# Convolution taps that read PSUM, and 1 + exp(-|d|) written by ScalarE, in the prelude of a fused cross-attention and FFN kernel

## What was changed

The context is kept with three columns of zeros ahead of it, so a projection of 259 columns holds the three columns before the block as well. `xp` is now one group of 128 channels a round (four rounds for a block where there were two), and the taps read the PSUM bank at four offsets: ScalarE the first, VectorE the other three, each after the one before. The copy to `xin`, its edge and the items for them are gone; `u2` is a buffer of its own. A bank M is free once VectorE has made its last tap. In the softplus, ScalarE writes 1 + e to `tmp2` (for half of the block ahead of the logarithm, for the other half in a new item `spw`), and VectorE makes ((1+e) - 1) - e in one instruction where it had two, and subtracts it. All five lists of items are new.

```diff
     "PE": """
-        xp0/0 xp1/0 bdt/0 dl0/0 bc0/0 dl1/0 xp0/1 bc1/0 bc2/0 bc3/0 xp1/1 bdt/1 bc4/0 ws0/0 dl0/1 ws1/0 dl1/1 bc5/0 bc6/0
...
+        xp0/0 xp1/0 xp2/0 xp3/0 xp0/1 xp1/1 bdt/0 xp2/1 dl0/0 dl1/0 bc0/0 bc1/0 xp3/1 bc2/0 bc3/0 bdt/1 bc4/0 dl0/1 bc5/0
...
@@ -304,10 +307,9 @@
         fout = sb("fout", [P, 1])
 
 
-        ctx_sb = sb("ctx_sb", [P, KC, SEQ])
+        ctx_sb = sb("ctx_sb", [P, KC, SEQ + TAPS - 1])
         zst = sb("zst", [P, KD, DM])
-        xin = sb("xin", [P, KD, T + 4])
-        edge = sb("edge", [P, KD, TAPS - 1])
+        u2 = sb("u2", [P, KD, T])[:, :, :]
         delta, du = [sb(f"delta{i}", [P, KD, T]) for i in range(2)], sb("du", [P, KD, T])
         dBu = [sb(f"dBu{i}", [P, KD, T]) for i in range(3)]
         tmp1, lnw = sb("tmp1", [P, KD, T]), sb("lnw", [P, KD, T])
@@ -367,7 +369,7 @@
             return place[:, 0:cols], place[:, cols:2 * cols]
 
 
-        u2, qk = xin[:, :, 0:T], tmp1
+        qk = tmp1
         qT = qk[:, 0:2, :].rearrange("p a b -> p (a b)")
         kT = qk[:, 2:4, :].rearrange("p a b -> p (a b)")
         gated = a[:, :, :].rearrange("p t n -> p (t n)").rearrange("p (c n) -> p c n", c=KD)
@@ -402,13 +404,13 @@
 
         bdt_read, m16_ready, stack_act, abs_ready, e_ready, lnw_ready, t_u, tz_ready, dA_ready, tanh_ready, ph_ready = sems(
             "bdt_read m16_ready stack_act abs_ready e_ready lnw_ready t_u tz_ready dA_ready tanh_ready ph_ready")
-        edge_kept, tap_ready, wvo_copied, abs_done, aexp, a_ready, c_ready, d_ready, acc0_ready, carried, z_step = sems(
-            "edge_kept tap_ready wvo_copied abs_done aexp a_ready c_ready d_ready acc0_ready carried z_step")
-        h_high, d_high, z_rooted = sems("h_high d_high z_rooted")
+        ctx_zeroed, tap_ready, wvo_copied, abs_done, aexp, a_ready, c_ready, d_ready, acc0_ready, carried, z_step = sems(
+            "ctx_zeroed tap_ready wvo_copied abs_done aexp a_ready c_ready d_ready acc0_ready carried z_step")
+        h_high, d_high, z_rooted, w_ready, corr_ready = sems("h_high d_high z_rooted w_ready corr_ready")
         w_high = sems("w_high0 w_high1 w_high2")
 
-        dve_step, xin_edge, xc_ready, u_ready, stack_dve, delta_ready, du_ready, mx_ready, p_norm, zn_ready = sems(
-            "dve_step xin_edge xc_ready u_ready stack_dve delta_ready du_ready mx_ready p_norm zn_ready")
+        dve_step, u_ready, stack_dve, delta_ready, du_ready, mx_ready, p_norm, zn_ready = sems(
+            "dve_step u_ready stack_dve delta_ready du_ready mx_ready p_norm zn_ready")
         scan_done, hc_ready, z_var, prep_dve, tern_done, tstat_ready, hs_ready, mask_ready, r_done = sems(
             "scan_done hc_ready z_var prep_dve tern_done tstat_ready hs_ready mask_ready r_done")
         wmax_ready, wdiag_ready, wsc_ready = sems("wmax_ready wdiag_ready wsc_ready")
@@ -471,8 +473,8 @@
                     elif kind == "ctxload":
                         if s:
                             round_done(sp, "k", 0, 2 * s - 1)
-                            round_done(sp, "xp", 1, 2 * s - 1)
-                        sp.dma_start(ctx_sb[:, :, :], ctxT[s, :, :].rearrange("(c p) l -> p c l", p=P))\
+                            round_done(sp, "xp", KD - 1, 2 * s - 1)
+                        sp.dma_start(ctx_sb[:, :, TAPS - 1:], ctxT[s, :, :].rearrange("(c p) l -> p c l", p=P))\
                             .then_inc(ctx_loaded, 16)
                     elif kind == "zload":
                         if s:
@@ -538,12 +540,12 @@
                     if kind == "xp":
                         if s == 0:
                             pe.wait_ge(w_first, 4 * 16)
+                            pe.wait_ge(ctx_zeroed, 1)
                         pe.wait_ge(ctx_loaded, 16 * (b + 1))
-                        for c in range(2):
-                            e = 2 * n + c
-                            for d in range(KC):
-                                last = nc.tensor.matmul(M2[:, c, :], inproj[:, d, e * P:(e + 1) * P],
-                                                        ctx_sb[:, d, half * T:half * T + T], start=(d == 0), stop=(d == KC - 1))
+                        for d in range(KC):
+                            last = nc.tensor.matmul(M[:, 0:T + TAPS - 1], inproj[:, d, n * P:(n + 1) * P],
+                                                    ctx_sb[:, d, half * T:(half + 1) * T + TAPS - 1],
+                                                    start=(d == 0), stop=(d == KC - 1))
                         last.then_inc(misc_ready, 1)
                     elif kind == "bdt":
                         pe.wait_ge(u_ready, s + 1)
@@ -615,7 +617,8 @@
                         pe.wait_ge(ctx_loaded, 16 * (b + 1))
                         w = wq_sb if kind == "q" else wk_sb
                         for d in range(KC):
-                            last = nc.tensor.matmul(M[:, :], w[:, d, :], ctx_sb[:, d, :], start=(d == 0), stop=(d == KC - 1))
+                            last = nc.tensor.matmul(M[:, :], w[:, d, :], ctx_sb[:, d, TAPS - 1:], start=(d == 0),
+                                                    stop=(d == KC - 1))
                         last.then_inc(misc_ready, 1)
                     elif kind == "e":
                         round_read(pe, "q", 0, s)
@@ -723,30 +726,19 @@
                     bank, M, M2, M4 = misc(kind, n, s)
                     if kind in ROUNDS and (kind, n) != ("bdt", 2) and kind not in ("e",):
                         round_done(act, kind, n, s)
-                    if kind == "xp":
-                        if s:
-                            act.wait_ge(du_ready, s)
-                            act.wait_ge(xin_edge, s)
-                            act.wait_ge(acc0_ready, s)
-                        if half == 0:
-                            nc.scalar.activation(edge[:, 2 * n:2 * n + 2, :], M2[:, :, T - TAPS + 1:], ACT.Copy)\
-                                .then_inc(edge_kept, 1)
-                        nc.scalar.activation(xin[:, 2 * n:2 * n + 2, TAPS - 1:TAPS - 1 + T], M2, ACT.Copy)\
-                            .then_inc(misc_free[bank], 1)
-                    elif kind == "conv":
-                        act.wait_ge(xin_edge, s + 1)
-                        round_read(act, "xp", n, s)
+                    if kind == "conv":
+                        round_done(act, "xp", n, s)
                         if s >= 2:
                             act.wait_ge(dA_ready, 2 * DS * (s - 1))
                         if s >= 2 and half == 0:
                             round_done(act, "t", KD - 1, s - 1)
-                        for e in (2 * n, 2 * n + 1):
-                            last = nc.scalar.activation(delta[s % 2][:, e, :], xin[:, e, 0:T], ACT.Identity,
-                                                        scale=par["conv_w"][:, e * TAPS:e * TAPS + 1],
-                                                        bias=par["conv_b"][:, e:e + 1])
-                        last.then_inc(tap_ready, 1)
+                        bank, M, M2, M4 = misc("xp", n, s)
+                        nc.scalar.activation(delta[s % 2][:, n, :], M[:, 0:T], ACT.Identity,
+                                             scale=par["conv_w"][:, n * TAPS:n * TAPS + 1],
+                                             bias=par["conv_b"][:, n:n + 1]).then_inc(tap_ready, 1)
                     elif kind == "u":
-                        act.wait_ge(xc_ready, 2 * s + 2)
+                        for r in range(KD):
+                            round_read(act, "xp", r, s)
                         if s:
                             act.wait_ge(gate_ready, s)
                         nc.scalar.activation(tmp1[:, :, :], delta[s % 2][:, :, :], ACT.Tanh, scale=0.5).then_inc(t_u, 1)
@@ -779,7 +771,13 @@
                         act.wait_ge(abs_ready, s + 1)
                         nc.scalar.activation(tmp1[:, :, :], tmp1[:, :, :], ACT.Exp, scale=-1.0).then_inc(e_ready, 1)
                         act.wait_ge(e_ready, s + 1)
+                        nc.scalar.activation(tmp2[:, :, :], tmp1[:, 0:2, :], ACT.Identity, bias=one[:, 0:1])\
+                            .then_inc(w_ready, 1)
                         nc.scalar.activation(lnw[:, :, :], tmp1[:, :, :], ACT.Ln, bias=one[:, 0:1]).then_inc(lnw_ready, 1)
+                    elif kind == "spw":
+                        act.wait_ge(corr_ready, 2 * s + 1)
+                        nc.scalar.activation(tmp2[:, :, :], tmp1[:, 2:4, :], ACT.Identity, bias=one[:, 0:1])\
+                            .then_inc(w_ready, 1)
                     elif kind == "exp":
                         k = s * DS + n
                         if k:
@@ -923,12 +921,19 @@
                     step(nc.vector.reciprocal(ln[kind].rs[:, 0:cols], ln[kind].sd[:, 0:cols]))
                     settle()
 
+                def correct(s, c):
+                    dve.wait_ge(w_ready, 2 * s + c + 1)
+                    part = tmp1[:, 2 * c:2 * c + 2, :]
```

(101 more changed lines are left out.)

317 lines of the change are left out of this document (144 added, 173 removed).

## What the kernel has to compute

```python
# layer 0: xattn (the part that the change touches is everything ahead of `step`)
x = jnp.einsum('ed,bld->bel', in_proj_w, hidden_states)          # 512 channels <- 256
xp = jnp.pad(x, ((0, 0), (0, 0), (DC - 1, 0)))
xc = jax.lax.conv_general_dilated(xp, conv_w[:, None, :], window_strides=(1,), ..., feature_group_count=DI)  # 4 taps
u = jax.nn.silu(xc + conv_b[None, :, None])
x_dbl = jnp.einsum('ke,bel->bkl', x_proj_w, u)
delta = jax.nn.softplus(jnp.einsum('er,brl->bel', dt_proj_w, dt_lo) + dt_proj_b[None, :, None])
...
def step(state, xs):                                              # 16 states for each channel
    state = state * dA + (d_t * u_t)[..., None] * B_t[:, None, :]
    y_t = jnp.einsum('ben,bn->be', state, C_t)
    return (state, y_t)
...
x = x + _L0_xattn_ref(ctx_1024, _layernorm(x), ...)
x = x + _L0_ffn_ref(_layernorm(x), ...)      # routed; gate and up 512 -> 1408, down 1408 -> 512
x = x + _L1_xattn_ref(_layernorm(x), ctx_1024, ...)
x = x + _L1_ffn_ref(_layernorm(x), ...)      # ternary weights, hidden 1365
```

## Where the time went without the edit

| | us |
|---|---|
| median of 3 runs | 1381.89 |
| lowest, highest | 1381.23, 1382.55 |
| the profiled execution: its time | 1379.1 |
| the profiled execution: its span | 1377.0 |

### One profiled run, no edit

One profiled execution on the slowest core, in us unless ns is written; L12 is line 12 of the kernel. 1 busy time (PEld: TensorE's weight loads), 2 busy tenths in 40 slices (PEclk: granted clock), 3 DMA queues, 4 the chain that ended last, 5 costly groups with the idle time before them and its releaser, 6 DMA issues. The chain is left out here.

```text
span 1377.0 us, 17578 instructions
## 1 busy us (share of the span) xinstructions
PE 1002.6 (73%) x5789; PEld 668.8 (49%) x5789; DVE 1106.8 (80%) x1975; ACT 796.0 (58%) x1712; POOL 749.1 (54%) x451
## 2 busy tenths in 40 slices
PE   5142404586576965989478987888679968999998
PEld 3021102363354743657245753565356735766766
DVE  3889998998887687689998989699889978985243
ACT  4469525355567556565667666665587565642252
POOL 0246551259734885069635983479439954970112
PEclk7556656689699986899778999999789989999999
DMA  9223212200000100000000000000000000000000
GB/s 363 79 78 105 87 54 70 73 14 1 30 1 2 47 1 0 1 1 32 32 0 16 31 1 1 1 32 1 31 1 1 32 0 1 14 19 0 1 1 31
DMA packets 20415, 44.31 MB, mean 32 GB/s; under 512 B 2090, under 2 KB 3626, under 8 KB 20324
## 3 DMA queue, kind: packets, MB, share of 16 engines
q1 hardware_dynamic: 20324, 43.18, 9.3%
HBM read 38.98 MB, written 4.19 MB: 31 GB/s over the span
## 5 line engine op out<-in xcount | busy, mean ns | idle before, releaser
L1288 POOL TENSOR_TENSOR acc<-acc,dBu 128x1024 f32<-128x1024 f32 x128 | 307.6, 2403 | 177.8 <-DVE dBu L962 164.7
L1281 POOL TENSOR_TENSOR dBu<-du,bcs 128x1024 f32<-128x1024 f32 x128 | 307.3, 2404 | 156.7 <-DVE du L1019 55.2
L797 ACT ACTIVATE DA<-delta,negA 128x256 f32<-128x256 f32 x512 | 222.9, 468 | 75.4 <-DVE dBu L962 67.5
L1294 POOL TENSOR_TENSOR arena<-arena 128x256 f16<-128x256 f32 (+1 forms) x176 | 122.4, 701 | 252.7 <-ACT arena L877 252.4
L962 DVE TENSOR_TENSOR dBu<-DA,bcs 128x512 f32<-128x512 f32 x256 | 177.2, 692 | 27.4 <-DVE DA L957 0.9
L957 DVE TENSOR_TENSOR_SCAN DA<-DA,carry,dBu 128x256 f32<-128x256 f32 x256 | 178.3, 742 | 14.3 <-POOL dBu L1281 10.5
L957 DVE TENSOR_TENSOR_SCAN DA<-DA,dBu 128x256 f32<-128x256 f32 x256 | 162.9, 682 | 11.9 <-POOL dBu L1281 5.8
L1122 DVE SCALAR_TENSOR_TENSOR arena<-arena,GU 128x256 f32<-128x256 f32 (+1 forms) x176 | 73.0, 415 | 86.2 <-ACT arena L871 85.8
L877 ACT ACTIVATE arena<-arena 128x256 f16<-128x256 f32 (+1 forms) x176 | 71.2, 410 | 72.8 <-DVE arena L1126 72.5
L567 PE MATMUL M<-low_rows,sel 96*128 96x256 bf16 x256 | 53.9, 300 | 79.8 <-ACT bcs L805 40.4
L647 PE MATMUL GU<-tT,wg_sb 128*128 128x256 f16 x352 | 97.3, 276 | 10.8 <-DVE arena L1126 5.8
(11 more groups left out here) (233 smaller groups left out, 2416.4 us busy)
## 6 DMA issues: line engine op xcount, KB each, us to landing
zst<-in_x SPq DMA_DIRECT2D x4, 1024.0 KB, 5.7
x<-in_x SPq DMA_DIRECT2D x8, 512.0 KB, 3.8
out_dram<-x SPq DMA_DIRECT2D x8, 512.0 KB, 2.8
wd_sb<-in_wd SPq DMA_DIRECT2D x1, 2560.0 KB, 24.8
arena<-in_w2T SPq DMA_DIRECT2D x10, 256.0 KB, 2.6
wg_sb<-in_wg SPq DMA_DIRECT2D x1, 2112.0 KB, 11.9
wu_sb<-in_wu SPq DMA_DIRECT2D x1, 2112.0 KB, 17.7
ctx_sb<-in_ctxT SPq DMA_DIRECT2D x4, 512.0 KB, 3.6
```

The source lines that it names most:

```text
L797: last = nc.scalar.activation(dA[j][:, i, :], delta[s % 2][:, e, :], ACT.Exp, scale=negA[:, e * DS + n:e * DS + n + 1])
L1281: nc.gpsimd.tensor_tensor(dBu[k % 3][:, :, :], du[:, :, :], b_row, ALU.mult).then_inc(dbu_ready, 1)
L1288: nc.gpsimd.tensor_tensor(acc[:, :, :], acc[:, :, :], dBu[k % 3][:, :, :], ALU.add)\
L1294: nc.gpsimd.tensor_tensor(pl[c % 3][0:m, :], pb[c % 3][0:m, :], ph[c % 3][0:m, :], ALU.subtract)\
```

## Timing with the edit

Run time went down by 1.6%.

The kernel after took 1359.54 us (median of 3, 1356.73 to 1360.88) where the kernel before took 1381.89 us. The ratio is 0.9842, 95% interval 0.9819 to 0.9865: faster by 1.6%, or 22.4 us. The profiled execution after has a span of 1357.8 us, 19.2 us less than before.

What follows compares the result with a forecast made beforehand. The prediction took VectorE to bound the kernel where the change acts. About 9 us off VectorE plus 2 us of waiting regained made 11 us less: 1371 us, between 1356 and 1387 us, with a 0.69 chance of faster by over 0.2%.

Steps and rivals of the forecast that it cites:

- Where the limit lies: VectorE bounds the first 1150 us, busy 145.65 of 160 us in one stretch; what it loses should show nearly in full.
- VectorE loses about 9 us: In the softplus and taps together: 9.6 us less for the softplus, 0.7 us more for the taps.
- softplus 9.6 us less: Softplus on VectorE: two fused 512-column instructions a block at 748 ns replace two pairs, 21.6 us becoming 12.0 us.
- taps 0.7 us more: VectorE's 96 taps: 42.0 us interleaved before, 42.7 us reading PSUM one after another at 415 ns with 30 ns between.
- The wait ahead of the first tap, 2 us back: Without the 0.59 us copy ahead of the first tap, VectorE regains 2 us of its 9.6 us wait there.
- ScalarE stays even: ScalarE loses 9.4 us of copies and gains 16 instructions writing 1 + e, at an estimated 0.6 us each.
- The bank held through three taps as the way to a slower kernel: B and C rows queue behind shared banks; half of 32 rounds delay the scan 1.3 us each: 21 us; slower given 0.19.

## Afterwards

### Why the prediction was right in direction and short by half in size

**The cause of the outcome.** The kernel became faster by 22.4 us because VectorE, the busiest engine until the last scan instruction, was busy for 18.7 us less (1106.8 to 1088.1 us) at unchanged idle time. The gain lies there: the last scan instruction ends 21.8 us earlier (1223.2 to 1201.4 us), and the stretch behind it is 2.5 us longer. 15.4 us of held time went: time in which an instruction of VectorE stood still until a running elementwise instruction of GpSimd had ended (61.4 us in 50 instructions before, 46.0 us in 40 after). 10.0 us of the instructions' own length went as well, 6.9 us of it in the softplus, of which 6.7 us do not show, since the interleaved taps of before overlapped and the new ones do not. What lets this happen is the pairing of new lists with taps that read a PSUM bank. With the new lists and the old instructions the kernel took 1387.57 us, 7 us more than before (the room that this kernel had to make in SBUF may account for some or all of it): 11 of 96 taps were held, 12.8 us. With the new lists and the new taps it took 1365.44 us; with the softplus too, 1359.54 us. And with the kernel after left as it is but for the taps' source, which was put in SBUF, it took 1396.27 us: 27 of the 96 taps were held for 31.3 us, and none is with the bank as source. Only at the start do the lists gain by themselves: the first block's scan ends at 206.5 us where it ended at 217.6 us, and at 206.4 us with the lists alone.

**Where the limit lies: right.** The prediction named VectorE as the bound, and held that what it loses shows nearly in full. Busy time fell by 18.7 us and the span by 19.2 us. With the old softplus put back into the kernel after, both rose by 7.1 us. It does not hold where idle time grows: with the new lists alone VectorE was busy for 1107.6 us, as before, and idle for 12.7 us more.

**VectorE loses about 9 us: this step failed; it lost 18.7 us.** It was summed from the instructions of the diff alone: softplus 9.6 us less, taps 0.7 us more. Measured, these are 7.7 us less (21.5 to 13.8 us; the new instruction has a mean of 863 ns, not 748, since two of 16 were held for 2.8 us; by itself it takes some 690 ns, and of the 21.5 us before 3.7 us were held time) and 4.2 us more (42.0 to 46.2 us; 482 ns a tap, not 415 ns and a gap of 30 ns). So its own terms give 3.5 us, less than half of what it said; the bulk, 15 us, is in other lines, and it had no term for that. About 12 us of it is held time that left them; with the lists alone the held time of all but the taps had fallen by 10.1 us already. 2.8 us are the four copies of the edge to `xin`, which the diff drops and the sum left out; one of them had been held for 2.1 us. The trace of before had the sign of the held time: groups whose largest duration lies far above the smallest, such as the ternary conversions of w1, at 576 to 2718 ns, and beside the long ones GpSimd's instruction can be found.

**The wait ahead of the first tap, 2 us back: right in size, in part by luck.** It fell from 9.5 to 6.8 us. But it was 15.1 us with the new lists alone: the lists added 5.6 us, and the new instructions took 8.3 us off, more than the copy of 0.59 us ahead of each.

**ScalarE stays even: right, and not the point.** Its busy time went from 796.0 to 792.8 us (the writes of 1 + e took 11.5 us, where 9.6 us were reckoned). But where its new instructions stand matters: with the new softplus alone, under the old lists, VectorE lost 7.9 us of busy time and yet the kernel took 1392.34 us, 12 us more than before, because VectorE was idle for 19.0 us more. 9.4 us of that is its wait for the logarithm behind the new instructions, which grew from 14.0 to 23.4 us, and 5.9 us its wait for ScalarE in the feed-forward stages. With the kernel after the wait for the logarithm is 3.9 us.

**The bank held through three taps as the way to a slower kernel: it did not come.** When ScalarE copied each projection to SBUF first, so that the bank was free before VectorE began, the kernel took 1390.0 to 1400.0 us, no less. That run also exposed the taps to GpSimd, so it shows that the trade is a bad one here, not what the held bank costs by itself. The traces bound that: VectorE's three longest waits for rounds of the two banks were 31.1 us before, 50.7 us with the new lists and the old instructions, where no bank is held through the taps, and 50.3 us after. The growth is the lists', not the held bank's. The scan's waits for its inputs were 25.2, 32.5 and 35.4 us in these three kernels. What the held bank costs in time by itself was not measured.

**Not settled.** The new taps under the old lists were not tried; the old lists have items for two projection rounds a block, not four. Which moves in the lists took the held time out of the layer norms' statistics was not tested one by one, and of the 12.7 us of idle time that VectorE had more with the lists alone, 5.6 us are seen ahead of the first tap and 2.6 us behind the last scan; the rest is a sum of waits that grew and shrank, for the two banks above all, and was not taken apart.

The Trainium skill, in "GPSIMD Engine Reference", section 1 Specifications, says that GpSimd's SBUF interfaces are shared with VectorE and contend with its instructions that have two SBUF inputs or run in a two-port mode; "SBUF — State Buffer", section "SBUF: two separate sides", calls it an exclusive lock held for the whole instruction. This case's traces agree: the tap with two SBUF inputs was held 27 times in 96, the same tap with one input in PSUM 0 times in 96, and the scans and products with the states in PSUM 0 times in 768, though 568 of these began in the kernel before while an instruction of GpSimd ran.

### What to carry to other kernels

Where GpSimd works beside VectorE, read the smallest, median and largest duration of VectorE's groups, not the mean: a spread of 2 us at one shape can be time held by GpSimd (here all 50 instructions more than 0.2 us above their shortest were), and a change of order or of an operand's place can win or lose it in lines that no diff shows. Let instructions that must run under GpSimd's work take one of their inputs from PSUM, if it is there anyway. And change the order together with the instructions: here the new lists alone gained nothing (up to 7 us slower) and the new softplus alone cost 12 us, while all together gave 22 us.

### What was not expected of the hardware

- Moving one input of a 128x256 instruction from PSUM to SBUF did not change its own length (471 ns at the shortest in both), but its largest duration went from 486 to 2556 ns beside GpSimd's instructions of 2.35 us, and 96 such instructions cost 37 us of kernel time.
- Held instructions chain: taps one after another met three GpSimd instructions in a row (6.24 us for three taps), because each leaves the next to start just after GpSimd's next one has begun. GpSimd's sum in that stretch took 2.52 us against 2.35 us.
- An instruction of 2 columns, 160 ns by itself, was held for as long as one of 512: one shift of the layer norm took 2328 ns in the kernel before.
